# Decoder layer on eight cores: self-attention denominators issued one pair later, one ternary pass behind the second centring

**Profiler page.** The page is one execution under the profiler, slowest core; times in us unless marked ns, Lnnn a source line. Parts: engine busy times, 40 slices in busy tenths (PEclk is TensorE's granted clock), DMA queues, the critical chain, the costliest instruction groups (busy, mean ns, idle before and its releaser), DMA issues.

```text
span 338.4 us, 5083 instructions; the slowest of 8 cores (333.1 to 338.4 us)
## 1 busy us (share of the span) xinstructions
PE 308.1 (91%) x2012; PEld 227.8 (67%) x2012; DVE 265.2 (78%) x362; ACT 159.8 (47%) x194; POOL 139.6 (41%) x107
## 2 busy tenths in 40 slices
PE   6999999999899996999999989989998859778695
PEld 6888987965433331334799879878897758756462
DVE  2598577888565898746367997989799999999952
ACT  1621202212888667869285456541535141636441
POOL 2279000000267473225156944051029297948200
PEclk9788888888888887688889979999999989979989
DMA  7988999799950137462000730400000000000001
GB/s 186 285 284 138 182 218 184 168 256 339 325 156 20 51 101 219 142 187 111 0 2 1 247 126 0 126 0 0 3 2 2 1 2 2 0 0 33 0 33 62
DMA packets 14023, 35.49 MB, mean 105 GB/s; under 512 B 1744, under 2 KB 2384, under 8 KB 12720
## 3 DMA queue, kind: packets, MB, share of 16 engines
q1 hardware_dynamic: 13344, 34.05, 36.8%
q0 software_dynamic: 656, 1.11, 1.1%
HBM read 29.07 MB, written 1.05 MB: 89 GB/s over the span
## 4 chain that ended last, share of the span: by engine, by line
PE 61%; DVE 26%; issue 8%; DMA 1%; ACT 1%; POOL 0%; ACTq 0%; SPq 0%; DVEq 0%
PE ps L503 5%; PE ps L560 5%; PE ps L521 5%; PE ps L534 4%; PE ps L591 4%; PE ps L584 3%; PE ps L586 3%; PE ps L585 3%; PE ps L474 3%; PE ps L576 3%; DVE sg L1355 3%; PE ps L493 2%; PE ps L448 2%; DVE hid_b L1378 2%; DVE gmax L1394 2%
## 5 line engine op out<-in xcount | busy, mean ns | idle before, releaser
L1214 DVE TENSOR_REDUCE negmax<-ps 128x2 f32<-128x1024 f32 x32 | 38.5, 1222 | 8.5 <-PE ps L503 8.5
L939 ACT ACTIVATE pt<-ps 128x1024 f32<-128x1024 f32 x32 | 31.2, 1023 | 11.1 <-PE ps L521 11.0
L503 PE MATMUL ps<-ks,qs 96*128 96x512 f32 x64 | 26.6, 501 | 0.0
L521 PEld LDWEIGHTS ps<-qs,ks 98*128 98x128 f32 x64 | 12.7, 226 | 20.6 <-ACT pt L939 14.3
L704 PE MATMUL ps<-had_sb,hid 128*128 128x128 f32 x128 | 19.1, 310 | 7.4 <-DVE hid L1366 3.4
L521 PE MATMUL ps<-qs,ks 98*128 98x512 f32 x64 | 23.2, 483 | 1.7 <-ACT pt L939 0.9
L704 PEld LDWEIGHTS ps<-had_sb,hid 128*128 128x128 f32 x128 | 17.5, 218 | 8.7 <-DVE hid L1366 3.7
L689 PE MATMUL ps<-fqT,gate_w 128*128 128x128 bf16 x256 | 17.8, 225 | 4.5 <-DVE sg L1355 4.5
L1638 POOL TENSOR_TENSOR psum<-pt,pt 128x1024 f32<-128x1024 f32 x4 | 9.9, 2476 | 28.7 <-ACT pt L939 14.6
L985 ACT ACTIVATE sgate<-sg 128x512 f32<-128x512 f32 x16 | 10.0, 631 | 24.5 <-DVE sg L1355 24.5
L1644 POOL DMA_DIRECT2D qs<-rows x4 | 2.4, 595 | 44.9 <-ACT rows L930 44.9
(11 more groups left out here) (196 smaller groups left out, 861.6 us busy)
## 6 DMA issues: line engine op xcount, KB each, us to landing
wox_sb<-in_wox SPq DMA_DIRECT2D x8, 512.0 KB, 11.5
wst<-in_gateT SPq DMA_DIRECT2D x4, 1024.0 KB, 12.2
wst<-in_upT SPq DMA_DIRECT2D x4, 1024.0 KB, 6.0
wst<-in_downT SPq DMA_DIRECT2D x4, 1024.0 KB, 6.6
qs<-parts SPq DMA_DIRECT2D x24, 128.0 KB, 9.0
wuqT_sb<-in_wuqT SPq DMA_DIRECT2D x2, 768.0 KB, 12.2
ks<-parts SPq DMA_DIRECT2D x12, 128.0 KB, 8.1
xcur<-in_x SPq DMA_DIRECT2D x4, 256.0 KB, 4.9
```

Of the source, the lines that this page charges most:

```text
L503: mm = pe.matmul(ps[:, b0 + u, :], qs[0:96, h + u, t * P:(t + 1) * P], ks[0:96, h // 2, :], start=True, stop=True)
L521: mm = pe.matmul(ps[:, b0 + u, :], ks[0:98, pair, kt * P:(kt + 1) * P], qs[0:98, 2 * pair + u, :], start=True, stop=True)
L939: act.activation(pt[j % 8][:, :], ps[:, b0:b0 + 2, :].rearrange("p b q -> p (b q)"), ACT.Exp, scale=SELF_SCALE).then_inc(sems["probs"], 1)
L1214: dve.tensor_reduce(negmax[:, t, h:h + 2], ps[:, b0:b0 + 2, :], AX.X, ALU.max, negate=True).then_inc(sems["smax"], 1)
```

**Starting point.**

| what | value |
| --- | --- |
| time, median of 3 runs | 340.88 us (340.56 to 341.12) |
| profiled execution | 340.47 us |
| span of its slowest core (core 4) | 338.4 us (cores 333.1 to 338.4) |
| PE busy | 308.1 us (91%) |
| DVE busy | 265.2 us (78%) |
| ACT busy | 159.8 us (47%) |
| POOL busy | 139.6 us (41%) |
| chain that ended last | PE 61%, DVE 26%, issue 8% |
| granted TensorE clock of core 4 | 0.878 |

**Computes.**

```python
x = x + attn(layernorm(x))        # 16 query heads of 32, 8 key heads, causal mask -1e4 on x of (512, 512)
x = x + xattn(layernorm(x), ctx, itok)   # 16 heads of 128 + 64 rotary, 64 context rows, latent of 192 and 128
x = x + ffn(layernorm(x))

def weight_quant(w):              # ternary weights
    scale = clip(mean(abs(w)), 1e-5)
    return clip(round(w / scale), -1, 1) * scale
def h_bitlinear(x, w):            # Hadamard, 8-bit activations, ternary weights
    return einsum('bsh,oh->bso', act_quant(fwht(x)), weight_quant(w))
# ffn: h_bitlinear(silu(h_bitlinear(x, w_gate)) * h_bitlinear(x, w_up), w_down), 512 -> 2048 -> 512
```

**Change tried.** Five edits, no arithmetic changed. Three short matmuls of ones on ones into bank 1, whose results nobody reads, stand in front of the first score job and two in front of the second. The denominators of head groups 0, 1 and 2 are issued at j = 10, 18 and 26 instead of 8, 16 and 24. On VectorE, scaling of gate quarter 1 moves behind the sums of step 5, and that of quarter 2 to the front of step 6. In cross-attention, the ternary pass over up quarter 2 moves from behind the first masking and centring to behind the second.

```diff
             pe.wait_ge(sems["vw"], 4)
+            warm_up(3, 1)
             scores(0)
+            warm_up(2, 1)
             scores(1)
...
                 if j == 16:
                     sum_weights(0)
-                if j and j % 8 == 0:
+                if j > 8 and j % 8 == 2:
                     denominators(j // 8 - 1)
...
                 if n == 4:
                     thresholds(0)
                     scaled(0)
+                elif n == 6:
+                    scaled(2)
                 if n and n % 2 == 0:
                     normalise_heads(n // 2 - 1)
                 sum_probabilities(n)
                 if n < 4:
                     copy_outputs(4 + n)
-                else:
-                    scaled(n - 3)
+                elif n == 5:
+                    scaled(1)
+                elif n == 6:
+                    scaled(3)
             normalise_heads(KC - 1)
...
             for quarter in range(2):
                 ternary(1, quarter)
             mask_and_centre(0)
-            ternary(1, 2)
             rotate_queries(1)
             denominators(0)
             mask_and_centre(1)
+            ternary(1, 2)
             denominators(1)
             ternary(1, 3)
             cross_low(0)
```

**Predicted.** TensorE was taken as full in self-attention apart from a 2.18 us stall, VectorE, fed by ScalarE's copies, as pacing cross-attention; 340.9 + 3 (self-attention) + 0.3 (fillers) + 5 (cross-attention) = 349 us, range 344.5 to 352.

**Outcome.** The kernel now needs 3.7% more time.

The changed kernel takes 353.71 us (median of 9 runs) where the kernel before takes 341.00 us (median of 10 beside it): a ratio of 1.0374, 95% interval 1.0352 to 1.0396. It is 12.7 us slower. The forecast was 349, with a range that ended at 352. The cores of one die can be granted another clock than those of the other, or than in the next run, and the slowest core sets the time, so a time is compared only with times taken beside it whose slowest cores had a like clock.

What follows compares the result with a forecast made beforehand.

Steps and rivals of the forecast that it cites:

- both mechanisms named for it: Self-attention: later denominators delay VectorE's normalisation and scaling, +3 us; cross-attention: the later ternary pass delays a load, +5 us.
- Self-attention, forecast +3: Self-attention stage: late normalisation, scaling, exponential and third denominators make it end near 149 us instead of 145.75.
- Three terms of the sum: Self-attention: exponential ends near 136.5 us, third denominators near 139.5, stage near 149 after reciprocal (3.36), 0.69 and 1.22 us.
- this exposed chain: Self-attention, before the last denominators: 3.36 us reciprocal, then 0.69 and 1.22 us, before lying behind other matmuls.
- The stall of 2.18 us: TensorE in self-attention, in front of the third denominators: should vanish as their wait moves behind one more pair.
- The strongest counter-case: Sums early enough, stall and slow matmuls go (-4), late transfer hidden by FFN-front slack: 336.5 us; faster 0.07.
- Fillers, forecast +0.3: Short matmuls added in self-attention: forecast to add 0.3 us.
- Cross-attention, forecast +5: Pass ends near 204.6 us instead of 195.2; late transfer delays ScalarE's copy to 215.4 from 210.41: +5 us.
- TensorE's 1.96 us stall at the rotation: Cross-attention, second rotation: the stall goes once the ternary pass (3.39 us) is moved away from it.

**Why the prediction missed.**

**Main cause of the outcome.** The change made the kernel 12.7 us slower (ratio 1.0374) in two separate places. In self-attention it lost 8.4 us, most of it by the denominators, issued one pair of score jobs later. The first two start VectorE's reciprocals, sums and scaling late. The third stand behind scores that wait for an exponential, and leave too little other work to cover the reciprocal and the sum that must follow them. With only the denominators moved, the kernel lost 5.1 us and the stage 6.6; with only the scaling moved, 0.8 (no clear change) and 1.2. In cross-attention it lost 4.4 us in the profiled execution: one ternary pass moved back delays a load, and ScalarE waits for the load in front of work that others need. With only this pass moved the kernel lost 5.9 us, and with two copies on ScalarE put ahead of the work that waits for the load it lost nothing.

**Direction: right.** The forecast was slower with a chance of 0.9, and both mechanisms named for it are the ones found. The size, 8 us in all, was too small; 353.7 lies above the range's upper end of 352.

**Self-attention, forecast +3, measured +8.4: the step that failed.** The chain was the right one: a late normalisation, late sums and a late scaling of gate quarter 1 on VectorE, ScalarE's exponential 27 behind it, the third denominators, then reciprocal and sum before the last ones. But the stage was to end near 149 us and ended at 154.5 on the slowest core. Three terms of the sum were too small, by 2.2, 1.6 and 1.4 us.

- Exponential 27 was to end near 136.5 us and ended at 138.7, because the scaling of quarter 1 in front of it ended near 135.8 and not near 133.5. The normalisation started 2.6 us late where about 2 were taken, and 133.5 leaves room only for short adds. The first of the two adds in front of the scaling took 3.19 us where the one behind it took 1.23, as GpSimd was at its own add from 129.00 to 132.16. In the kernel before, the scaling stood at this place and took the delay (3.38 us against 1.28); moving it handed the delay to the sums, so the new order gave no gain. The Trainium skill, "SBUF — State Buffer", section "Who interferes with whom", says that VectorE and GpSimd share a port pair under an exclusive lock, and that a VectorE `tensor_tensor` with both inputs in SBUF contends with GpSimd's reads for it. The trace agrees: the add, issued at 130.06, ended 1.1 us after GpSimd's ended.
- From the end of exponential 27 to the end of the third denominators 3 us were taken, and it was 4.6 (138.7 to 143.3). One of the pair's two scores waited for the same exponential, and after a stall of 4.19 us the matmuls ran slow: eight weighing matmuls took 1.94 us against 1.26 elsewhere in the stage. TensorE was granted 0.50 of full speed, its lower level of 1.2 GHz, from 134 to 142 us, after stalls of 0.66 and 1.64 us, and 0.81 again from 143 on.
- The tail behind the start of the last denominators was taken as unchanged, 4.3 us, and took 5.7: it stands behind a further stall of 3.03 us, and the granted clock was 0.50 again from 150 to 152 us.

**How the parts add up.** The first two denominators alone, one pair later, lengthened the stage by 3.2 us and the kernel by 2.1. The third alone lengthened the stage by 4.3 and the kernel by 1.6. With the scaling's 1.2 the parts come to 8.7 us of the stage, near the 8.4 of the whole change (9.6 with what the fillers saved, below), so each part costs something by itself. Two edits of the changed kernel show the same from the other side. With only its third denominators put back the stage shrank by 5.0 us and the ratio went to 1.0235, though ScalarE still waited 3.80 us for the late scaling. With ScalarE rounding the signs of quarter 1 after exponential 27 instead of before it, the 4.19 us stall vanished and the one before the last denominators fell from 3.03 to 1.44 us; the ratio was 1.0248, with a wide interval (1.014 to 1.0356) and on a chip with a higher clock, so how much this edit gives back is not shown.

**What the third denominators are worth.** From their end to the start of the last ones VectorE needs about 5.5 us (3.36 reciprocal, 0.69 multiply, 1.22 sum and the waits). In the kernel before, two pairs of scores and weighings covered this; one pair later, only one pair is left, 2.6 us of matmuls. The forecast counted this exposed chain at nearly its length (5.3 us), but started it at 139.5 us instead of 143.3.

**The stall of 2.18 us was to vanish: it did,** and so bought nothing: TensorE's wait for the sums became a wait for exponentials, which depend on the same VectorE work. The strongest counter-case, a gain of 4 us from that stall and the slow matmuls behind it, would have needed the sums to stay on time. (Its time of 336.5 us does not follow from its terms: 340.9 less 4 is 336.9.)

**Fillers, forecast +0.3: not borne out.** The five short matmuls did not delay the first scores (86.77 us from the start, 86.85 before) and filled the waits of 0.35 and 0.25 us in front of them. In the kernel before, five of eight cores were then granted 0.50 of full speed for some microseconds, and needed 1.2 us or more longer than the other three to the matmul that sums the gate weights. With the fillers this happened on none of 16 cores (the changed kernel, and the same with its third denominators back): all needed 31.8 us. Without the fillers, but with the same instructions on TensorE up to there (only the first two denominators late), all eight needed 33.1 to 34.2. So the fillers saved about 1.2 us of this stage where the clock would have fallen, and the other edits lost that much more than the 8.4 shows. What they are worth in the time of the kernel is open, as they were not run alone. The three other edits, each alone and on another chip, add up to 11.8 us (5.1, 0.8, 5.9) of the 12.7.

**Cross-attention, forecast +5, measured +4.4: right.** TensorE's 1.96 us stall at the rotation went as forecast. The pass over up quarter 2 frees the place into which down quarter 2 is loaded. It ended at 212.6 us, and ScalarE could start on the loaded weights at 219.1, 6.5 us later; its 1.91, 1.91 and 0.19 us bring the copy of the transposed probabilities to 222.95. VectorE idled 7.33 us and TensorE 7.75. With the copies put ahead of these signs and the pass left late, stage B (from the output projection to the first SiLU) came down from 103.77 to 99.09 us, and the kernel took 338.87 us where the kernel before took 340.49. So it was the order on ScalarE that turned a late load into lost time.

**What to carry to other kernels.**

Before an instruction is moved behind a wait that looks shorter, follow what its result starts: an operation that begins a ring (here denominators, reciprocal, multiply, sum and the next denominators) costs more when less work is left to run beside the ring, even if its own wait is gone. When a reader of a staged buffer moves, look for the transfer that it releases, for the first user of that transfer, and for what stands behind that user in its queue. Take a duration from the same neighbourhood in time, not from the shortest row of its kind: when one engine's instructions are reordered beside a busy neighbour, the slow duration goes over to whoever stands there. And look at the clock behind short waits: a few idle tenths of a microsecond can cost more in slow matmuls than in waiting.

**What the runs showed of the hardware.**

- An add of two SBUF buffers (128x1024, fp32) on VectorE took 1.21 to 1.23 us with GpSimd idle and up to 3.20 us beside GpSimd's adds; a scaling of 128x2048 took 1.28 and 3.38 us. GpSimd's own add took 2.37 us alone and up to 3.17 beside VectorE's.
- A reciprocal of 128x512 out of PSUM took VectorE 3.36 us, a multiply of the same size 0.69.
- After waits of 0.35, 0.25 and 0.25 us at the start of self-attention five of eight cores of the kernel before were granted 0.50 of full speed (1.2 GHz) for some microseconds, and their clock from 88 to 110 us was 0.72 to 0.76 on average; the other three stayed at 0.81. With five short matmuls in the first two of these waits all eight cores of the changed kernel were granted 0.81.
- The granted clock from 110 to 130 us, in the middle of self-attention, was 0.81 of full speed on the chips that gave 341 us for the kernel before. That lies between the two levels of 1.2 and 2.4 GHz. On the chip where the kernel before took 329.48 us, the cores of two kernels of this series were granted 0.97 to 1.00 from 88 to 110 us. The Trainium skill, "TensorE: Matmul & The Clock Gate", Part 1, states a peak-current limiter that takes a die to 13/16 of the clock once three of its cores run dense matmuls. The 0.81 agrees with it, and the other chip's 0.97 to 1.00 shows that the same matmuls do not meet it on every chip. Times of two kernels are therefore only compared on one chip.
